# Second block's attend as 32x32 products in two parts, without block-diagonal copies

**Trace summary.** How to read it: one execution, slowest core, us unless ns; L and a number is a source line. 1 busy time by engine, 2 the same in 40 slices (tenths; PEclk the granted TensorE clock), 3 DMA queues, 4 the chain that set the end, 5 groups by cost and what they waited for, 6 DMA issues and landing times.

```text
span 736.4 us, 17183 instructions
## 1 busy us (share of the span) xinstructions
PE 706.3 (96%) x6777; PEld 534.1 (73%) x6777; DVE 405.9 (55%) x802; ACT 328.3 (45%) x641; POOL 246.5 (33%) x195
## 2 busy tenths in 40 slices
PE   8999999999999999999999995799999899999996
PEld 7887777778777777877787774446655468888884
DVE  6725446435644644474455434457378876557563
ACT  5436435335444543453354422302476745554451
POOL 2721651563265246425633643100685000000000
PEclk9999999999999999999999997899999999999999
DMA  8440522532352344235234543000020034545431
GB/s 339 147 172 5 152 54 101 148 85 94 121 150 53 110 136 121 66 112 150 62 109 128 159 139 126 2 0 1 1 86 2 15 103 138 153 138 190 153 115 59
DMA packets 37159, 77.20 MB, mean 105 GB/s; under 512 B 6016, under 2 KB 24064, under 8 KB 34048
## 3 DMA queue, kind: packets, MB, share of 16 engines
q1 hardware_dynamic: 36400, 74.55, 32.8%
q10 hardware_dynamic: 720, 2.10, 0.8%
HBM read 58.80 MB, written 2.10 MB: 83 GB/s over the span
## 4 chain that ended last, share of the span: by engine, by line
PE 89%; DVE 4%; ACT 2%; issue 2%; SPq 1%; DMA 1%; POOL 0%; DVEq 0%; POOLq 0%; ACTq 0%
PE bank L492 69%; PE bank L765 3%; PE bank L705 3%; PE bank L530 3%; PE bank L562 3%; SPq L271 1%; PE bank L555 1%; PE bank L753 1%; PE bank L741 1%; PE bank L737 1%; PE bank L607 1%; PE bank L668 1%; ACT pbd L1015 1%; DMA w_scan<-in_ffn_w 1%; PE bank L639 1%
## 5 line engine op out<-in xcount | busy, mean ns | idle before, releaser
L492 PE MATMUL bank<-ctxT,wkT 128*128 128x512 f32 x768 | 187.9, 397 | 0.0
L492 PE MATMUL bank<-wvT,ctxT 128*128 128x512 f32 x768 | 176.9, 389 | 0.0
L492 PEld LDWEIGHTS bank<-ctxT,wkT 128*128 128x128 f32 x768 | 140.6, 188 | 41.3 <-issue 11.6
L492 PEld LDWEIGHTS bank<-wvT,ctxT 128*128 128x128 f32 x768 | 144.1, 188 | 29.9
L428 POOL TENSOR_TENSOR biasmask<-relbias,maskf 128x1028 f32<-128x1028 f32 x32 | 70.2, 2219 | 176.7 <-DVE turned L1209 175.0
L1187 DVE TENSOR_TENSOR Pn<-bank,biasmask 128x257 f32<-128x257 f32 x128 | 45.5, 419 | 140.6 <-PE bank L530 140.6
L492 PE MATMUL bank<-xn3T,wT 128*128 128x512 f32 x384 | 93.8, 396 | 1.5 <-DVE wT L1329 0.9
L492 PEld LDWEIGHTS bank<-xn3T,wT 128*128 128x128 f32 x384 | 71.8, 188 | 20.0 <-DVE wT L1329 1.7
L883 ACT COPY V<-bank 128x512 f32<-128x512 f32 x64 | 37.7, 589 | 107.9 <-PE bank L492 107.7
L878 ACT ACTIVATE kT<-bank,biases 128x512 f32<-128x512 f32 x64 | 44.0, 690 | 88.4 <-PE bank L492 56.6
L400 POOL TENSOR_TENSOR ctxT<-ctxs,ctxT 128x2048 fp32r<-128x2048 f32 x15 | 69.3, 4618 | 9.3 <-ACT qT L917 9.3
(11 more groups left out here) (148 smaller groups left out, 828.3 us busy)
## 6 DMA issues: line engine op xcount, KB each, us to landing
ctxs<-in_ctx SPq DMA_DIRECT2D x15, 1024.0 KB, 5.7
PT<-turned SPq DMA_DIRECT2D x240, 64.0 KB, 2.0
w_int<-in_ffn_w SPq DMA_DIRECT2D x24, 512.0 KB, 3.8
w_scan<-in_ffn_w SPq DMA_DIRECT2D x16, 576.0 KB, 3.7
w_int<-in_ffn_w SPq DMA_DIRECT2D x24, 256.0 KB, 2.6
xres<-in_x_bt SPq DMA_DIRECT2D x2, 1024.0 KB, 11.7
xres<-in_x_tb SPq DMA_DIRECT2D x1, 2048.0 KB, 8.7
masku<-in_mask SPq DMA_DIRECT2D x16, 64.2 KB, 5.0
```

Source lines behind the costliest of these rows:

```text
L492: ins = pe.matmul(dst, lhs(a), rhs(b), start=first and n == 0, stop=last and n == len(passes) - 1)
```

**Old kernel.**

| what | before |
|---|---|
| median of 3 runs | 737.7 us |
| profiled execution, its own time | 738.28 us |
| its span in the profile | 736.4 us |
| TensorE busy (matmul) | 706.3 us, 96% |
| VectorE / ScalarE / GpSimd busy | 405.9 / 328.3 / 246.5 us |
| granted TensorE clock, mean | 0.987 |
| granted TensorE clock from 530 to 592 us | 1.00 |
| first attend of the second block starts | 537.14 us |
| last output product of the second block ends | 592.0 us |
| TensorE idle before the last output product but one, and before the last attend | 0.71 us, 1.16 us |

**Computes.**

```python
def _L0_attn_ref(x, q_weight, v_weight, out_w, out_b):
    q = jnp.einsum('tbm,mhd->tbhd', x, q_weight)
    q_sq = jnp.einsum('tbhd,tbhd->tbh', q, q)
    squared_dist = q_sq[:, None] + q_sq[None, :] - 2.0 * jnp.einsum('tbhd,sbhd->tsbh', q, q)
    attn_weights = jax.nn.softmax(-squared_dist * inv_sqrt_d, axis=1)
    A = jnp.einsum('mhd,nhd->hmn', q_weight, q_weight) * inv_sqrt_d
    XA = jnp.einsum('tbm,hmn->tbhn', x, A)
    PXA = jnp.einsum('tsbh,sbhm->tbhm', attn_weights, XA)
    PXAV = jnp.einsum('tbhm,mhd->tbhd', PXA, v_weight).reshape(x.shape[0], x.shape[1], -1)
    return PXAV @ out_w.T + out_b

x = x + _L0_xattn_ref(_layernorm(x), ctx_1024, ctx_1024, mask, ...)
x = x + _L0_attn_ref(_layernorm(x), q_weight, v_weight, out_w, out_b)
x = x + _L0_ffn_ref(_layernorm(x), w_gate, w_up, w_down)
```

**Patch.**

`pbd`, its zeroing and its copies go. Attend is 64 products of 32 rows x 32 columns with 32 columns moving, in two parts: sequences 0 and 1, then 2 and 3, each into its own bank by n % 2, so each part fills one half of two banks. The output product of tile i-1 stands between the two parts of tile i. `zT` and `p2T` are double, and the copy to `zT` is two copies that reorder. Some third-block turns use other banks.

```diff
@@ -150,7 +150,7 @@
         R = Region(a_at, b_at - a_at)
         woT = R.put("woT", [P, DC, D])
         w2 = R.put("w2", [P, G, D])
-        pbd = Region(a_at).put("pbd", [P, H, 4, Q32])
+        p2T = Region(a_at).put("p2T", [P, 2, H, Q32])
         R = Region(b_at, c_at - b_at)
         mbd = R.put("mbd", [P, G, P])
         xh_first = R.put("xh_first", [P, 4, D])
...
@@ -161,9 +161,9 @@
         q2n = Region(p_at, m_at - p_at).put("q2n", [P, NT, D])
         q2bd = Region(m_at, q_at - m_at).put("q2bd", [P, 2, G, 4, HG, Q32])
         R = Region(o_at, kt_at - o_at)
-        lg2, e2, p2, p2T = (R.put(n, [P, H, Q32]) for n in ("lg2", "e2", "p2", "p2T"))
+        lg2, e2, p2 = (R.put(n, [P, H, Q32]) for n in ("lg2", "e2", "p2"))
         dq = R.put("dq", [P, 2, H, Q32])
-        zT = R.put("zT", [P, G, P])
+        zT = R.put("zT", [P, 2, G, P])
         R = Region(small_at)
         qsq = R.put("qsq", [P, NT, H])
         m2, s2, rs2 = (R.put(n, [P, H]) for n in ("m2", "s2", "rs2"))
...
@@ -242,7 +241,8 @@
         Q_BANK = ((4, 5, 6, 7), (0, 1, 2, 3))
         QN_BANK = (4, 7, 4, 7, 6, 7, 6, 7)
         X2_BANK = (0, 1, 4, 7)
-        X3_BANK = ((5, 6, 7, 0), (2, 0, 2, 0))
+        X3_BANK = ((6, 7, 0, 1), (2, 0, 2, 0))
+        Z_BANK = (2, 5)
         GATE_BANK = (2, 0)
         UP_BANK = (3, 1)
 
...
@@ -458,9 +458,6 @@
             for u in range(2):
                 ins = pool.memset(q2bd[:, u], 0.0)
             ins.then_inc(q2bd_zero, 1)
-            pool.wait_ge(r1_filled, NT)
-            pool.memset(pbd[:], 0.0).then_inc(zero_made, 1)
-            pool.wait_ge(zero_made, 1)
             pool.wait_ge(q2bd_zero, 1)
             for i in range(NT):
                 pool.wait_ge(q2_made, 4 * (i // 4) + 4)
...
@@ -744,25 +741,37 @@
                                         start=False, stop=g == G - 1, skip_group_check=True)
                 ins.then_inc(l_filled, 1)
 
-            def attend2(i):
-                pe.wait_ge(pbd_made, i + 1)
-                if i >= 1:
-                    pe.wait_ge(z_moved, i)
+            def attend2(i, part):
+
+                if part == 0:
+                    pe.wait_ge(p2T_made, i + 1)
+                    if i == 0:
+                        pe.wait_ge(q2_made, 8)
+                        pe.wait_ge(qn_made, 1)
+                    else:
+                        pe.wait_ge(z_moved, 2 * i)
+                else:
+
+                    pe.wait_ge(z_filled, 2 * i + 1)
+                pe.sem_inc(passed, 1)
                 for h in range(H):
                     g, r = divmod(h, HG)
-                    ins = pe.matmul(bank[2][r * Q32:(r + 1) * Q32, g * P:(g + 1) * P],
-                                    q2n[:, i, h * HD:(h + 1) * HD], pbd[:, h].rearrange("p n t -> p (n t)"),
-                                    start=True, stop=True, skip_group_check=True)
+                    for n in (2 * part, 2 * part + 1):
+                        rows = slice(n * Q32, (n + 1) * Q32)
+                        ins = pe.matmul(bank[Z_BANK[n % 2]][r * HD:(r + 1) * HD,
+                                                            part * P + g * Q32:part * P + (g + 1) * Q32],
+                                        q2n[rows, i, h * HD:(h + 1) * HD], p2T[rows, i % 2, h, :],
+                                        start=True, stop=True, skip_group_check=True)
                 ins.then_inc(z_filled, 1)
 
             def project2(i):
-                pe.wait_ge(z_moved, i + 1)
+                pe.wait_ge(z_moved, 2 * i + 2)
                 if i == 0:
                     pe.wait_ge(qn_made, 4)
                 if i >= 2:
                     pe.wait_ge(x2_made, i - 1)
                 for g in range(G):
-                    ins = pe.matmul(bank[3 + i % 2][:], zT[:, g, :], w2[:, g, :], start=g == 0, stop=g == G - 1)
+                    ins = pe.matmul(bank[3 + i % 2][:], zT[:, i % 2, g, :], w2[:, g, :], start=g == 0, stop=g == G - 1)
                 ins.then_inc(y_filled, 1)
 
             queries2(0, (0, 1))
...
@@ -777,13 +786,14 @@
             logits2(1)
             queries2(1, (2, 3))
             for i in range(NT):
-                attend2(i)
+                attend2(i, 0)
+                if i:
+                    project2(i - 1)
+                attend2(i, 1)
                 if i < 4:
                     turn_q2(4 + i)
                 if i + 2 < NT:
                     logits2(i + 2)
-                if i < NT - 1:
-                    project2(i)
 
             def turn_x3(half, k):
                 b = bank[X3_BANK[half][k]]
...
@@ -997,23 +1007,16 @@
                 act.activation(sq[:, i % 2], bank[QN_BANK[i]][:], ACT.Square).then_inc(qn_made, 1)
 
             def z_out(i):
-                act.wait_ge(z_filled, i + 1)
-                if i >= 1:
-                    act.wait_ge(y_filled, i)
-                act.copy(zT[:].rearrange("p g c -> p (g c)"), bank[2][:]).then_inc(z_moved, 1)
+                act.wait_ge(z_filled, 2 * i + 2)
+                if i >= 2:
+                    act.wait_ge(y_filled, i - 1)
+                for j in range(2):
+                    act.copy(zT[:, i % 2].rearrange("p g (h j s) -> p j h g s", h=2, j=2)[:, j],
+                             bank[Z_BANK[j]][:, 0:2 * P].rearrange("p (h g s) -> p h g s", h=2, g=G)).then_inc(z_moved, 1)
 
             def exps2(i):
                 act.wait_ge(l2_made, i + 1)
                 act.activation(e2[:], lg2[:], ACT.Exp, scale=2.0 * INV).then_inc(e2_made, 1)
-
-            def pbd_out(i):
-                act.wait_ge(p2T_made, i + 1)
-                if i >= 1:
-                    act.wait_ge(z_filled, i)
-                for n in range(4):
-                    rows = slice(n * Q32, (n + 1) * Q32)
-                    ins = act.copy(pbd[rows, :, n, :], p2T[rows, :, :])
-                ins.then_inc(pbd_made, 1)
 
             def x3_out(half, k):
                 act.wait_ge(x3_filled, DC * half + k + 1)
...
@@ -1031,8 +1034,6 @@
             q2_out(1, (1,))
             exps2(0)
             q2_out(1, (2,))
-            act.wait_ge(zero_made, 1)
-            pbd_out(0)
             q2_out(1, (3,))
 
             def gu_hi_(n, par):
...
@@ -1056,8 +1057,6 @@
                     gu_hi_(0, 0)
                 if i < 4:
                     qn_out(4 + i)
-                if i + 1 < NT:
-                    pbd_out(i + 1)
 
             def ffn_step(n, par, last=False, turn=None, root=False):
                 if not last:
...
@@ -1350,9 +1349,9 @@
                 link2(dve.tensor_reduce(s2[:], e2[:], AX.X, ALU.add))
                 link2(dve.reciprocal(rs2[:], s2[:]))
                 link2(dve.tensor_tensor(p2[:], e2[:], hs(rs2[:]), ALU.mult))
-                if i:
-                    dve.wait_ge(pbd_made, i)
-                dve.transpose(p2T[:].rearrange("p h s -> p (h s)"), p2[:].rearrange("p h s -> p (h s)")
+                if i >= 2:
+                    dve.wait_ge(z_filled, 2 * i - 2)
+                dve.transpose(p2T[:, i % 2].rearrange("p h s -> p (h s)"), p2[:].rearrange("p h s -> p (h s)")
                               ).then_inc(p2T_made, 1)
                 if i == 7:
                     ln_rstd(0, 5)
```

More of the change, by code:

```diff
@@ L194, in perceiver_kernel @@
         d_in = [sem(f"d_in{i}") for i in range(2)]
-        const_made, zero_made, passed, pool_step = (
-            sem(n) for n in ("const_made", "zero_made", "passed", "pool_step"))
+        const_made, passed, pool_step = (
+            sem(n) for n in ("const_made", "passed", "pool_step"))
         wk_hi, wk_lo, c0_hi, c0_lo, wv_hi, wv_lo, wq_lo = (
@@ L224, in perceiver_kernel @@
         qn_filled, qn_made = sem("qn_filled"), sem("qn_made")
-        dq_made, l_filled, e2_made, p2T_made, pbd_made = (
-            sem(n) for n in ("dq_made", "l_filled", "e2_made", "p2T_made", "pbd_made"))
+        dq_made, l_filled, e2_made, p2T_made = (sem(n) for n in ("dq_made", "l_filled", "e2_made", "p2T_made"))
         q2bd_zero = sem("q2bd_zero")
```

**Predicted.** The prediction took TensorE, almost never idle at 7.1 us a tile in the second block's loop, as the bound, with a ring through VectorE added. Small products 3, waits 7, less 1 back: 9 us slower, 746.5 us, range 743 to 750.

**Outcome.** Slower: a run takes 2.0% more time than it did.

The changed kernel takes 752.27 us (median of 4, 750.58 to 754.82), the kernel before beside it 737.75 us: a ratio of 1.0196 with a 95% interval of 1.016 to 1.0232, slower by 14.5 us. The forecast was 746.5 us, range 743 to 750. The profiled execution is the longest of the four, 754.82 us, with a span of 752.8 us.

What follows compares the result with a forecast made beforehand.

Steps and rivals of the forecast that it cites:

- a ring: Second block's loop: output product, VectorE's residual sum, softmax to transpose, attend's second part, next product; period about 8.35 us.
- The waits tile by tile: TensorE before second-block attend: about 0.85 us on tiles 2 to 4, 1.3 on 5 and 6, 3.3 on 7.
- the wait for the last q2 copy: Start of the second block's attend, which now waits for that copy: 0.6 us.
- The price of the small products: Second block's attend, 128 instructions instead of 32 at 11 ns each: 0.4 us more a tile, 3 us over eight.
- The block-diagonal copies: ScalarE's copies in front of second-block attend: removing them gains nothing except about 1 us at the last tile.
- The step that failed: Total over the second block and first feed-forward products: 3 + 7 - 1 = 9 us slower.
- One microsecond was to come back: First feed-forward products: operands get ready in time, about 1 us back.

**Why the prediction was right in its direction and its main mechanism, and wrong in its size.**

**The main cause: VectorE's residual sum stood in front of the softmax of the next tile but one.** The prediction said that, with the output product one tile behind, a ring closes through VectorE, about 8.35 us a turn: TensorE's output product, VectorE's residual sum of it and then the softmax up to the transpose, one part of attend, and the next output product, each waiting for the one before. Measured are 8.46 us a turn, and 8.9 us of waits for the transpose in six waits. The sum's place decides: with nothing but the residual sum of tile i-2 (and the statistics taken of it) moved behind the transpose of tile i, the kernel took 741.28 us in place of 752.27 us, and the turn fell to 7.45 to 7.49 us. The ring by itself, at full clock, is worth 8.4 us of the stage from the first attend to the last output product: the stage took 66.58 us with added products filling the waits, 0.15 us of them beyond the waits, and 58.06 us with the sum moved.

**The waits tile by tile: right.** Forecast were 0.85 us on tiles 2 to 4, 1.3 us on tiles 5 and 6 and 3.3 us on tile 7, 8.45 us in all. Measured were 0.94 to 0.95, 1.33 and 3.4 us, 8.9 us in all. At the start 0.6 us was forecast for the wait for the last q2 copy, and 0.72 us came; but the kernel before already waited 0.28 us there, for the block-diagonal copies, so 0.44 us were new.

**The price of the small products: right.** Forecast was 0.4 us a tile, 3 us in all, from the 11 ns of a product of the first block's attend. At full clock the 64 instructions of one part took 0.68 us on the chain, 10.6 ns each, and with the sum moved the spacing of output products was 0.35 to 0.39 us longer than before (7.45 to 7.49 against 7.10 us). The Trainium skill's page "TensorE: Matmul & The Clock Gate" (section "Wait — 56ns, not 53.3ns?") says that the distance from start to start "never drops below ≈25 ns however small N is"; by that figure, as an estimate, 128 instructions would take 3.2 us a tile. These traces disagree, with 10.6 ns for products of 32 rows and 32 columns whose neighbours use different rows or columns of the array, and the measurement decides.

**The block-diagonal copies: right.** They were said to cost only about 1 us, at the last tile, since ScalarE did not set the time. ScalarE's busy time fell from 328.3 to 307.8 us. In the kernel before, the last tiles had two waits of TensorE:

```profile
580.75 3.70 PE L765 MATMUL bank<-w,zT 128*128 128x512 f32 x8 [0.71 <-ACT zT L1003]
585.60 1.08 PE L753 MATMUL bank<-pbd,q2n 128*32 128x128 f32 x32 [1.16 <-ACT pbd L1015]
```

With the sum moved, one wait of 0.79 us is left of these 1.87 us, so 1.1 us came back, and none in the middle tiles, where attend had not waited for the copies.

**The step that failed: the sum took all work at full clock.** It had no term for the granted clock, and in the profiled run the clock is the largest single piece of the miss. It fell twice there: 0.59 from 540.2 to 544.4 us and 0.50 from 596.1 to 601.6 us. The turn and the logits in the first stretch took 1.6 us longer than in other tiles, the output product of tile 6 took 6.45 us instead of 3.64 us, and attend ahead of it 0.14 us more: 4.6 us, where the profiled run lies 8.3 us above the forecast of 746.5 us. The size changes from run to run: the four timed runs took 754.82, 753.08, 751.46 and 750.58 us at mean clocks of 0.981, 0.984, 0.986 and 0.985. Of the median's 5.8 us above the forecast the clock is a smaller part. With products in TensorE's waits and no fall in the profile, on another chip, the kernel still took 12.1 us more than the kernel before beside it (748.52 against 736.41 us), where the changed kernel took 14.5 us more: by this comparison 2.4 us are the clock's, and the two intervals overlap. The rest is in the terms below.

The kernel before had shown that such falls happen in this program: 0.51 from 473 to 478 us, in the first block, behind waits of 2.06 and 0.95 us. It ran the whole stage of the second block at 1.00.

The Trainium skill's page "TensorE: Matmul & The Clock Gate" (section "What's actually happening") ties the clock to how busy TensorE has been; the trace agrees at the last tile, where the fall follows 3.4 us without work. It does not explain all. With three added products in that wait the clock fell a tile earlier, behind a wait of 1.34 us, and the time stayed at 752.05 us. With the output product in its old place it fell behind a wait of 0.7 us (5.40 us for tile 6's product), while the kernel before waited 0.71 and 1.16 us there and kept its full clock. Why it falls at tile 0 in some runs is open.

**A stop that the sum did not have.** Where the clock stayed full at tile 0, TensorE stood 1.07 us (in one profile 1.81 us) inside attend of tile 1, waiting for no engine, until four weight loads were through; with the loads later, the stop was gone. In the profiled run of the changed kernel only 0.05 us of it is left, as the work ahead of it was slowed by the low clock. So a full clock would have given back about 3.6 us of the 4.6 us and not all, as an estimate from the stage of the changed kernel, 69.99 us, and that with products in every wait, 66.58 us, 0.15 us of them the added products'. The price of the small products was read from the first 80 instructions of the first block's last attend; the same attend then stood 2.06 us, and the prediction gave that no term.

**Smaller terms.** One microsecond was to come back at the first feed-forward products; from the end of the last output product to the end of the kernel it was 144.4 us before and 144.1 us after, so 0.2 us came. The first attend started 1.53 us later (538.67 against 537.14 us). The wait for the q2 copy explains 0.44 us of it; the other 1.1 us were lost earlier, where nothing was changed, and no run tells why. The waits were 0.6 us above the forecast, counted against what the kernel before waited, and a part of attend behind a wait takes 0.74 us and not 0.68 us, about 0.4 us in all.

The account of the two profiled spans closes: 1.5 us before the first attend, 15.1 us in the stage, 0.2 us back, 16.4 us in all. The stage's 15.1 us are 8.4 us of ring, 4.6 us of low clock, and 2.05 us that the stage still keeps with the sum moved, the weight loads held back and the clock full: about 3 us of small products less about 1 us of the last tile's old wait.

**What to carry to other kernels.**

When one engine's work is moved a tile later, follow the result to the in-order engine that takes it, and look at what that engine has queued behind it: if a step that is not urgent (here a residual sum) stands in front of one that is (the softmax), the later product makes the softmax later too, and with it the next attend. Count what stands on the waiting engine between the moved work and its next need, and compare it with the other engine's chain; both come from rows of the old trace and here gave each wait within 0.1 us. And where a change opens holes in TensorE's work, leave room above the sum for a lower clock: here it was 4.6 us in the profiled run.

**What the runs showed of the hardware that was not expected.**

- Each fall of the granted clock cost 1.6 to 2.8 us, and whether it falls differs between runs of one kernel: with the output product put back, two runs took 742 us at a mean clock of 0.986 and 0.987, and three took about 745 us at 0.982 and 0.983.
- One part of attend, 32 products of 32 rows and 32 columns in 64 instructions, ran in 0.68 us, 10.6 ns an instruction, hardly faster than the first block's 128-row products of 32 columns (0.90 us for 80, 11 ns); using a quarter of the rows bought next to nothing.
- TensorE stood 1.07 us in the middle of attend, waiting for no engine, while four weight loads kept the DMA engines full; with the loads 8 us later the gap was gone. In the first block it stood 2.06 us in the same way with the DMA engines almost idle.
